# Layer 0 of a two-layer attention kernel: two batches a loop turn, operands ahead of the y store, mask expansion in step 15, residual in quarters

**Profiler page.** How to read it: one execution, slowest core, us unless ns; L and a number is a source line. 1 busy time by engine, 2 the same in 40 slices (tenths; PEclk the granted TensorE clock), 3 DMA queues, 4 the chain that set the end, 5 groups by cost and what they waited for, 6 DMA issues and landing times. The chain is left out here.

```text
span 3944.0 us, 49352 instructions
## 1 busy us (share of the span) xinstructions
PE 3674.5 (93%) x14816; PEld 2140.7 (54%) x14816; DVE 2094.4 (53%) x2730; ACT 1949.0 (49%) x2831; POOL 1925.9 (49%) x1047
## 2 busy tenths in 40 slices
PE   4889999999999999999999757899999999999997
PEld 3546555556565465565565324455555555555554
DVE  4454452543534543534534213677777686868676
ACT  1234444454453444453453532665657575757564
POOL 0366687687686785786876960022213130303030
PEclk8999999999999999999999977999999999999998
DMA  6254535444464554355353214336454554646352
GB/s 209 85 151 140 168 104 153 148 128 144 130 177 120 138 161 139 120 160 157 104 152 118 56 41 125 96 99 179 116 169 127 152 151 133 187 109 202 96 157 78
DMA packets 249877, 530.40 MB, mean 134 GB/s; under 512 B 45008, under 2 KB 50768, under 8 KB 247536
## 3 DMA queue, kind: packets, MB, share of 16 engines
q1 hardware_dynamic: 249584, 526.81, 45.3%
HBM read 326.65 MB, written 115.34 MB: 112 GB/s over the span
## 5 line engine op out<-in xcount | busy, mean ns | idle before, releaser
L1292 POOL TENSOR_TENSOR zacc<-zacc,prob 128x1024 f32<-128x1024 f32 x448 | 1072.2, 2397 | 295.0 <-ACT prob L856 294.2
L856 ACT ACTIVATE prob<-ps_t 128x1024 f32<-128x1024 f32 x512 | 524.9, 1025 | 1043.0 <-PE ps_o L691 515.9
L1151 DVE TENSOR_REDUCE nmax<-ps_s 128x1 f32<-128x1024 f32 x512 | 626.0, 1223 | 776.9 <-PE ps_s L675 776.2
L1864 ACT ACTIVATE prob<-ps_s,nmax 128x1024 f32<-128x1024 f32 x512 | 569.6, 1113 | 504.8 <-DVE nmax L1993 502.1
L1993 DVE TENSOR_REDUCE nmax<-ps_s 128x1 f32<-128x1024 f32 x512 | 602.0, 1217 | 228.8 <-PE ps_s L1695 214.3
L1707 PE MATMUL ps_o<-prob,vs 128*64 128x512 f32 x2048 | 500.0, 609 | 5.0 <-DVE vs L2004 4.4
L691 PE MATMUL ps_o<-prob,vt 128*64 128x512 f32 x2048 | 500.5, 610 | 1.1 <-ACT prob L856 1.1
L656 PE MATMUL ps_t<-qa,ka 128*128 128x512 f32 x1024 | 458.2, 448 | 37.5 <-ACT prob L856 28.5
L675 PE MATMUL ps_s<-ka,qa 128*128 128x512 f32 x1024 | 359.0, 432 | 65.6 <-DMA ka<-mask_rows 43.3
L657 PE MATMUL ps_t<-qb,kb 70*128 70x512 f32 x1024 | 408.4, 399 | 0.0
L2174 POOL TENSOR_TENSOR al<-stage,ah 128x1024 fp32r<-128x1024 f32 x32 | 76.1, 2377 | 603.5 <-ACT ah L1912 603.5
(11 more groups left out here) (227 smaller groups left out, 5311.1 us busy)
## 6 DMA issues: line engine op xcount, KB each, us to landing
wm<-split_weights SPq DMA_DIRECT2D x114, 512.0 KB, 4.4
split_queries_keys<-sh SPq DMA_DIRECT2D x128, 256.0 KB, 2.0
split_queries_keys<-sl SPq DMA_DIRECT2D x128, 256.0 KB, 2.2
wqk<-split_qk_weights SPq DMA_DIRECT2D x60, 512.0 KB, 4.3
xraw<-in_x SPq DMA_DIRECT2D x8, 2048.0 KB, 7.9
qa<-split_queries_keys SPq DMA_DIRECT2D x32, 512.0 KB
ka<-split_queries_keys SPq DMA_DIRECT2D x32, 512.0 KB
qb<-split_queries_keys SPq DMA_DIRECT2D x32, 512.0 KB
```

The costliest lines, as they stand in the source:

```text
L856: act.activation(prob[SLOT[i]][:], ps_t[:], ACT.Exp).then_inc(exp_ok, 1)
L1151: dve.tensor_reduce(nmax[:, at:at + 1], ps_s[:], AX_X, ALU.max, negate=True).then_inc(max_ok, 1)
L1292: pool.tensor_tensor(zacc[j][:], zacc[j][:], prob[SLOT[2 * s + j]][:], ALU.add).then_inc(zacc_ok, 1)
L1864: act.activation(prob[SLOT[i + j]][:], ps_s[j][:], ACT.Exp, bias=nmax[:, n:n + 1], accum_out=zsum[:, n:n + 1]).then_inc(exp_ok, 1)
```

**Timings so far.**

| what | value |
|---|---|
| median of 3 runs (lowest to highest) | 3946.81 us (3942.06 to 3952.17) |
| the profiled execution: its own time, its span | 3946.14 us, 3944.0 us |
| PE, DVE, ACT, POOL busy over the span | 93%, 53%, 49%, 49% |
| loop turns of layer 0 start (table load of ScalarE) | from 394 to 1769 us, 275 us each |
| PE busy in 669 to 944 us, granted clock | 267.83 of 275 us, 0.99 |
| granted clock in 944 to 970 us | 0.93 |
| ScalarE's idle before a turn's table load, the load | 3.2 us, 1.28 us |
| y store of 1024 KB, issue to landing | 4.5 / 5.4 / 6.6 us (min, median, max) |
| first operands (qa, ka) of a batch issued | 942.3 to 946.0 us |
| wait of a score tile for the exponential at the turn | 0.81 us, at 944.57 us |

**Reference program.**

```python
def _L0_conv_ref(x, Wq, bq, Wk, bk, Wv, bv, Wo, bo, Wsp, bsp, Wse1, bse1, Wse2, bse2, gamma, beta):
    sp = jnp.einsum('bchw,nc->bnhw', x, Wsp) + bsp[None, :, None, None]
    m = jax.nn.sigmoid(sp)
    mg = _adaptive_avg_pool2d(m, GH, GW)
    mg = (mg > 0.5).astype(x.dtype)
    mask = mg[..., ih[:, None], iw[None, :]]
    pooled = x.mean(axis=(2, 3))
    h1 = jax.nn.relu(pooled @ Wse1.T + bse1)
    cw = jax.nn.sigmoid(h1 @ Wse2.T + bse2)
    xf = (x * cw[:, :, None, None]).reshape(B, C, N).transpose(0, 2, 1)
    Q = heads_split(xf @ Wq.T + bq)
    K = heads_split(xf @ Wk.T + bk)
    V = heads_split(xf @ Wv.T + bv)
    scores = jnp.einsum('bhnd,bhmd->bhnm', Q, K) / d ** 0.5
    mf = mask.reshape(B, heads, N)
    bias = (1.0 - mf[:, :, :, None] * mf[:, :, None, :]) * NEG
    w = jax.nn.softmax(scores + bias, axis=-1)
    attn = jnp.einsum('bhnm,bhmd->bhnd', w, V)
    attn = attn.transpose(0, 2, 1, 3).reshape(B, N, C)
    attn = attn @ Wo.T + bo
    y = _layernorm(xf + attn, gamma, beta)
    return y.transpose(0, 2, 1).reshape(B, C, H, W)
```

**Modification.** The six-turn loop becomes three turns of two batches on every engine. At the end of a batch's last step the issue queue loads the next batch's keys and first operands, and only then stores the second half of y. The residual is loaded in quarters of two channel chunks each: one in step 7, one in step 8, two in step 9. The gate rows are spread after the operands of step 8. The mask is expanded in step 15 and stored in step 16. The sum on GpSimd of step 11 comes after the first accumulation of that step. The hunks that repeat the loop edit for TensorE and VectorE are left out.

```diff
--- before.py
+++ after.py
@@ -164,7 +164,7 @@
         z_ps, zc_ok, stage_ok, ze_ok, zn_ok, mul_ok, at_ok = (
             sem(n) for n in ("z_ps", "zc_ok", "stage_ok", "ze_ok", "zn0_ok", "mul_ok", "at_ok"))
         zi_in, z2_ok = sem("zi_in"), sem("z2_ok")
-        res_in = [sem("res_in0"), sem("res_in1")]
+        res_in = [sem(f"res_in{n}") for n in range(4)]
         pre_ok, wo_ps, y_ok, tot_ok = (sem(n) for n in ("pre_ok", "wo_ps", "y_ok", "tot_ok"))
         lm_ps, cen_ok, sq_ok, ssq_ok, lv_ps, rc_ok, re_ok, rv_ok, ru_ok, rn_ok, nrm_ok, fin_ok = (
             sem(n) for n in ("lm_ps", "cen_ok", "sq_ok", "ssq_ok", "lv_ps", "rc_ok", "re_ok", "rv_ok", "ru_ok", "rn_ok",
@@ -296,10 +296,11 @@
                     for c in range(CC):
                         sp.dma_start(xq[:, c, :], x[one(b), :, c, :].rearrange("o p n -> (o p) n")).then_inc(x_in, 16)
 
-                def load_residual(b, g):
+                def load_residual(b, n):
+                    g, own = n // 2, slice(n % 2 * 2, n % 2 * 2 + 2)
                     sp.wait_ge(wsp_in, 16)
-                    sp.dma_start(home(b)[:, g], x[one(b), :, :, g * HALF:(g + 1) * HALF]
-                                 .rearrange("o p c n -> (o p) c n")).then_inc(res_in[g], 16)
+                    sp.dma_start(home(b)[:, g, own], x[one(b), :, own, g * HALF:(g + 1) * HALF]
+                                 .rearrange("o p c n -> (o p) c n")).then_inc(res_in[n], 16)
 
                 def store_y(b, g):
                     sp.wait_ge(wsp_in, 16)
@@ -384,17 +385,22 @@
                         load_first_operands(mb + 1 + (u + 1) // PAIRS, nxt, mb * 448 + 1344 if nxt == 0 else None)
                         load_second_queries(nxt)
 
+                def begin_pair(kind, mb, s):
+                    if not (kind == "first" and s == 0):
+                        wait(sp, t_ps, mb * 2 * S + 2 * S + 2 * s)
+                        load_second_keys(s // NT, 1)
+                    first_operands(kind, mb, s)
+
                 def step(kind, mb, s):
                     u, t = s // NT, s % NT
                     it = mb * PAIRS + PAIRS + u
                     nxt = (u + 1) % PAIRS
                     prev = evicted(kind, s)
                     late = kind == "first" and s <= NT
-                    if t == 0 and not (kind == "first" and s == 0):
-                        wait(sp, t_ps, mb * 2 * S + 2 * S + 2 * s)
-                        load_second_keys(u, 1)
-                    if t == 0 and not late:
-                        first_operands(kind, mb, s)
+                    if t == 0 and s and not late:
+                        begin_pair(kind, mb, s)
+                    if kind == "full" and s == 8:
+                        spread_gate(mb + 2)
                     if prev and prev[0] == "qk":
                         q = prev[1]
                         store_qk(mb, q)
@@ -411,24 +417,29 @@
                     if t == NT - 1 and ahead(kind, u):
                         load_maxima(it + 1, nxt)
                     if kind == "last" and s == 9:
-                        for g in range(NH):
-                            sp.wait_ge(res_in[g], B * 16 - 16)
-                            sp.wait_ge(qk_ps, B * 16)
-                            load_residual(B - 1, g)
+                        sp.wait_ge(qk_ps, B * 16)
+                        for n in range(4):
+                            sp.wait_ge(res_in[n], B * 16 - 16)
+                            load_residual(B - 1, n)
+                    if kind == "last" and s == 4:
+                        sp.wait_ge(v_ps, mb * NT + 2 * NT)
+                        for n in range(4):
+                            load_residual(mb, n)
+                    if kind == "full":
+                        if s == 7:
+                            sp.wait_ge(se1_ps, mb + 3)
+                            load_residual(mb, 0)
+                        if s == 8:
+                            load_residual(mb, 1)
+                        if s == 9:
+                            for n in (2, 3):
+                                load_residual(mb, n)
                     if kind != "first":
-                        for g, at in enumerate((4, 5) if kind == "last" else (7, 9)):
-                            if s == at:
-                                if kind == "last":
-                                    sp.wait_ge(v_ps, mb * NT + 2 * NT)
-                                else:
-                                    sp.wait_ge(se1_ps, mb + 3)
-                                load_residual(mb, g)
-                        for g, at in enumerate((26, 31)):
-                            if s == at:
-                                sp.wait_ge(fin_ok, mb * UNITS + g * CC + CC)
-                                store_y(mb, g)
+                        if s == 26:
+                            sp.wait_ge(fin_ok, mb * UNITS + CC)
+                            store_y(mb, 0)
                     if kind != "last":
-                        if s == 7:
+                        if s == 7 and kind == "first":
                             spread_gate(mb + 2)
                         if s == 4:
                             sp.wait_ge(v_ps, mb * NT + 2 * NT)
@@ -440,7 +451,7 @@
                         if s == (12 if kind == "first" else 8):
                             sp.wait_ge(qk_ps, mb * 16 + 32)
                             load_x(mb + 2)
-                        if s == 11:
+                        if s == 16:
                             store_mask(mb + 2)
                         if s == 27:
                             if kind == "first":
@@ -455,6 +466,12 @@
                                      wsplit[:].rearrange("p h n -> p (h n)").bitcast(F32)).then_inc(ws_out, 16)
                         if ahead(kind, u):
                             sp.dma_start(wr[:], w_raw[one(it + 1)].rearrange("o p n -> (o p) n")).then_inc(wr_in, 16)
+
+                    if s == S - 1 and kind != "last":
+                        begin_pair("full", mb + 1, 0)
+                    if s == S - 1 and kind != "first":
+                        sp.wait_ge(fin_ok, mb * UNITS + UNITS)
+                        store_y(mb, 1)
 
                 for i in range(2):
                     sp.sem_inc(qd_out[i], 1)
@@ -498,9 +515,10 @@
                 load_maxima(0, 0)
                 for s in range(S):
                     step("first", -1, s)
-                with sp.Fori(0, B - 2) as mb:
-                    for s in range(S):
-                        step("full", mb, s)
+                with sp.Fori(0, (B - 2) // 2) as twice:
+                    for mb in (twice * 2, twice * 2 + 1):
+                        for s in range(S):
+                            step("full", mb, s)
                 for s in range(S):
                     step("last", B - 2, s)
                 spread_inverse(B * PAIRS - 1)
...
@@ -888,7 +907,7 @@
 
                 def residual(mb, k):
                     g, o = k // CC, k % CC
-                    act.wait_ge(res_in[g], mb * 16 + 16)
+                    act.wait_ge(res_in[k // 2], mb * 16 + 16)
                     act.wait_ge(cs_ok, mb * 2 + 3)
                     act.activation(home(mb)[:, g, o, :], home(mb)[:, g, o, :], ACT.Identity, bias=vec_at("bo", o),
                                    scale=cw_old[:, o:o + 1]).then_inc(pre_ok, 1)
@@ -1026,10 +1045,11 @@
                 maxima_rows(0)
                 for s in range(S):
                     step("first", -1, s)
-                with act.Fori(0, B - 2) as mb:
+                with act.Fori(0, (B - 2) // 2) as twice:
                     act.preload_act_table_set("natural_log_exp_and_others")
-                    for s in range(S):
-                        step("full", mb, s)
+                    for mb in (twice * 2, twice * 2 + 1):
+                        for s in range(S):
+                            step("full", mb, s)
                 act.preload_act_table_set("natural_log_exp_and_others")
                 for s in range(S):
                     step("last", B - 2, s)
@@ -1202,7 +1222,7 @@
                             pool(b, 1)
                         if s == 9:
                             cell_rows(b)
-                        if s == 10:
+                        if s == 15:
                             cell_mask(b)
 
                 dve.memset(mean_w[:], 1.0 / C)
...
@@ -1348,7 +1369,7 @@
                     if t in (2, 4) and not (kind == "first" and s < NT):
                         refine(it - 1, t // 4)
                     if kind != "first":
-                        if s - 9 in range(UNITS) and (s - 9) % CC:
+                        if s - 9 in range(UNITS) and (s - 9) % CC and s != 11:
                             total(mb, s - 9)
                         for g, o, at in ((0, 1, 15), (0, 2, 16), (0, 3, 17), (1, 1, 21), (1, 2, 22), (1, 3, 23)):
                             if s == at:
@@ -1362,6 +1383,8 @@
                                 if s == NORMAL_AT[g][o]:
```

(22 more changed lines are left out.)

**After the run.** The kernel now needs 1.4% less time.

The changed kernel takes 3894.75 us (median of 4 runs, 3890.45 to 3901.13), the kernel before 3949.49 us in the same comparison: a ratio of 0.9863, with a 95% interval of 0.984 to 0.9887. That is 54.7 us, or 1.4%, where 20 us were forecast.

What follows compares the result with a forecast made beforehand. TensorE was taken to bound the stretch, so only idle gaps could be won: step 9's 10 us and the mask's 12 us make 22 us, cut to 20 for the next wait, giving 3926 us, between 3908 and 3946.

Steps and rivals of the forecast that it cites:

- the three sources: TensorE idle gaps in layer 0: step 9 operands 10 us, mask 12 us, batch boundary 0 to 3 us.
- The boundary: Batch boundary: y store lands before operands are issued; they need about 14 us regardless, so the 2.6 us wait stays.
- The turn's own price: Loop turns and table loads cost TensorE 0.8 us, just before the operand wait, which absorbs it.
- Two batches a turn: Layer 0 loop: half of the turns and table loads vanish, gaining 0 to 3 us.
- Step 9: Residual quarter, with gate rows behind the operands, removes the 1.7 us operand wait in six batches: 10 us.
- The mask: Expanding it in step 15, where no search runs, removes 1.7 us of row-maximum wait in seven batches: 12 us.
- the feared other side: Mask issues in step 16 stall query stores, evictions and exponentials, some 5 us in seven batches: about 3960 us; slower 0.08.
- The clock: Granted-clock dip of 0.93 behind the boundary wait, counted only if that wait fell as well.
- the case that the boundary wait fell: Batch boundary: five times 2.6 us and the clock dip of 0.93 also won, bringing about 3905 us.

**Why the prediction was wrong.**

The change brought 54.7 us (3949.5 to 3894.75 us), and the forecast was 20 us. The direction, the place (idle gaps of TensorE in layer 0) and two of the three sources were right. One source was called nil and is the largest miss, and none of the three was priced with the clock.

**The main cause of the outcome** is that idle gaps of TensorE in every batch are gone: the wait for operands behind the batch boundary, the wait for the exponential at the loop turn, the wait for operands in step 9 and the wait for a row maximum in step 11. With them went nine spells of 3.4 us in which TensorE ran at 1.2 instead of 2.4 GHz. In layer 0, from the start of the loop on, that is 54.3 us of 1841.4. Three parts of the change did it. The order of the queue at the batch boundary, put alone into the kernel before, brought 20.5 us (ratio 0.9948). The mask's move alone brought 19 us (0.9951). Residual and gate rows, put back alone in the changed kernel, cost 21 us (0.54%). The two lone gains leave 15 us of the 54 for the third; each ratio is uncertain by about 0.17%, some 6 to 7 us, so how far the parts overlap is open.

**The boundary: the failed step.** The prediction said that the y store was down before the operands were issued, so that the 2.6 us of wait behind the boundary would stay. It saw rightly that operands need 14 us from issue to search, and they still do (13.9 us). It did not ask why they were issued when they were. Their buffers are free when the last score tiles of the batch are done, 4.7 us after TensorE's last transposition of row maxima. At the five loop turns the issue came only at 8.1 to 8.6 us. At the loop's exit, with the same store ahead, it came at 4.71 us. That row was in the trace of before. The store was down in time only because the issue was late: at each of the five turns the keys went out 0.1 to 0.3 us before the store had landed. With the operands ahead of the store both delays went, and the five pairs of heads that begin a batch took 25 us less (353.0 to 328.0 us), where nothing was forecast.

**What held it** is the store and the turn together. With 1 MB of y going out just ahead of a turn, ScalarE stood 3.2 to 4.6 us before its first instruction behind the turn; with the store behind the operands it stood 1.6 to 2.4 us, and at the loop's exit not at all. With the turn ahead of the operands but no store ahead of the turn, the issue came at 4.71 us and the kernel took 3887.93 us. With the store ahead inside an unrolled body, it came at 4.7 us as well. Only store, then turn, then operands gave 8.1 us or more. The Trainium skill, "Runtime: NRT & Kernel Launch", section "Instruction fetch mechanics", says that a taken branch to a target outside the loaded window forces a DMA fetch before execution goes on; ScalarE's idle time at each turn, and none at the exit, agrees. That the turn takes longer behind a large transfer is what these runs show; that its fetch queues behind the store in the DMA engines is inferred from the issue coming just as the store lands, and not shown.

**The turn's own price was too small.** The prediction put it at 0.8 us of TensorE's time, absorbed by the operand wait behind it. In the trace of before TensorE waited 0.8 to 1.6 us for the exponential at the five turns, 6.3 us in all, and the operand wait behind it stood at 2.4 to 2.7 us all the same. With the store behind the operands this wait is gone, with one batch a turn as well as with two.

**Sparing the wait of the issue was not enough.** With the operands ahead of the turn but the store still ahead of them, the issue came at 4.7 us and the kernel still took 3914.82 us, by its ratio 16.6 us more than the change (0.42%). ScalarE stood 4.5 to 4.6 us at the turns, TensorE waited 2.1 to 2.4 us for its exponential, and inside the body the operands came 1.3 to 2.6 us late, 14.5 to 15.8 us after their issue. So the 14 us do not hold whatever stands ahead, as the prediction had it, and the order of store and operands is the working part.

**Two batches a turn: right to expect little.** The prediction gave it 0 to 3 us. With one batch a turn and all else kept the kernel took 3892.18 us, against 3894.75: no gain. The same section of the Trainium skill says that kernels prefer full unrolling for this reason; here, with the store out of the way, halving the turns showed none in the time of the kernel, and 2.8 us in the five pairs that begin a batch.

**Step 9: the mechanism right, the size half.** The prediction took away 1.7 us in six batches, 10 us. With residual and gate rows back alone the wait returned at 1.9 to 2.4 us, the keys of step 8 were issued 8.1 to 8.5 us behind the last transposition instead of 5.0 to 5.4 us, and the cost was 21 us. Five half-clock spells came back with it. The quarter was not tried apart from the gate rows; the 2.8 us of gate issues just ahead of the keys nearly cover the difference.

**The mask: the mechanism right, the size short.** The prediction took 1.7 us in seven batches, 12 us; the move alone gave 19 us. The pairs of steps 8 to 15, where the wait stood, gave 13 us of it. Most of the rest, 4.5 us, came in the pairs that begin a batch, which have the same waits but fewer half-clock spells. Why a spell follows some of these waits and not others is open. On the feared other side, the mask's stores did hold the queue for 14.1 us in step 16, but the pairs in which they do (steps 16 to 23) took 394.3 us in six batches before and after. The changed kernel waits for projection weights in step 26, at most 0.9 us in a batch; so it does with the mask back in step 11.

**The clock: the missed term in all three.** The prediction named the dip of 0.93 behind the boundary, and counted it only for the case that the boundary wait fell. The records of before show nine half-clock spells, each behind an operand wait, at 1.7 us of lost work: 15 us. They vanished with the waits.

**What stays open.** Behind layer 0's last transposition the profiled runs take 1714.2 us before and 1722.7 us after, though layer 1 is the same code; its weights are waited for 10.8 us instead of 6.6. With one batch a turn it was 1715.4 us. Ahead of the loop the changed kernel is 9.5 us shorter, which no term of the prediction named. Neither was followed.

**What to carry to other kernels.**

When an operand lands late, split the delay before pricing it: when its buffer was free, when it was issued, when it landed; here landing took about 14 us before and after, and the 3.4 to 3.9 us between free and issued were most of the prize. Put no large transfer just ahead of a loop turn: issue what the next turn needs first, and stores last. Price a gap of TensorE with the clock behind it, which here added 15 us to 38 us of idle time.

**What the hardware showed.**

- Short VectorE operations wait for whole GpSimd instructions. With the mask back in step 10, two TENSOR_SCALARs on 28 numbers a partition took 4.47 us beside three GpSimd accumulations end to end, and 2.23 us beside two. With the mask in step 10, the order of one GpSimd sum made 0.5% over the kernel (ratios to before 0.9966 and 0.9914). The Trainium skill, "SBUF — State Buffer", section "Who interferes with whom", says that a VectorE instruction in a two-port mode and GpSimd exclude each other for a whole instruction; the rows agree, as the VectorE operations end when the accumulations end; in which mode they ran no trace shows.
- Slow VectorE operations cost nothing where no search is due. In step 15 the copies into the mask rows take 0.90 us each instead of 0.16, 46.6 us in all instead of 5.3, and the kernel is faster:

```profile
L1134 DVE COPY wide<-cells 8x35 f32<-8x35 f32 (+1 forms) x56 | 46.6, 896 | 0.8
L1114 DVE COPY wide<-cells 8x35 f32<-8x35 f32 (+1 forms) x56 | 5.3, 158 | 0.8
```

  The first line is from the groups of VectorE after the change, the second from those of before.
- With a 1 MB store just ahead of a loop turn ScalarE's idle time at the turn was 3.2 to 4.6 us; without it, 1.6 to 2.4 us.
- Of the eleven operand waits in the eleven pairs of before, nine, of 1.7 to 2.7 us, were followed by a spell of 3.4 us at half clock; two, of 1.2 and 1.7 us, were not.
